# First attention of a four-stage block: causal masks moved from TensorE to VectorE and GpSimd, and the values product moved between two pairs of score products

## The chip, the cores and the metric

One Trainium2 chip; the program runs on one of its cores. The metric is the device time of one execution, in microseconds (us); the kernel before was run three times for it. Engines are named as the profile names them: PE (TensorE products; PEld its weight loads), DVE (VectorE), ACT (ScalarE), POOL (GpSimd) and SP (the queue that issues DMAs). Every engine works through its own instructions in order, and engines wait for each other through semaphores.

## What is computed

The block runs a GRU over `x`, a causal attention over the GRU's states, a second attention over 256 channels and a mixture of experts, with residual sums. The change lies in the first attention alone:

```python
# b = 8 batch rows, T = 256 tokens, d = 512; 32 query heads of 16, 8 key heads
scores = jnp.einsum('bkgtd,bksd->bkgts', qg, k) / jnp.sqrt(hd)
causal = jnp.tril(jnp.ones((T, T), dtype=bool))
scores = jnp.where(causal, scores, -jnp.inf)
attn = jax.nn.softmax(scores, axis=-1)
ctx = jnp.einsum('bkgts,bksd->bkgtd', attn, v)
out = ctx @ Wo + b_out
```

## The kernel before

The stages follow one another; the first attention is `first_attention`. Its work goes by **steps**: a step `Q` is one key head of one batch row, four query heads; `lq` (0 to 7) is the step within its batch row `b` (0 to 7), and two steps make a unit `u`. All order is written out by hand: each engine has its own block with a function `unit(u, l, b0)`. The first two batch rows and the last two are unrolled, the four between run in a loop of two rounds.

Each head is scored twice. `scores` gives q by k into one of two PSUM banks `a_s`, and DVE takes each query's maximum from it (`maxima`), two units ahead of use. POOL splits the maxima into three bf16 parts (`split_max`), PE turns them (`max_turn`), ACT copies them (`max_out`) and SP stores them into rows of `q_st` (`store_max`), so that `scores_t`, the product k by q in one of two banks `a_t`, comes out with the maximum subtracted. ACT takes the exponential into `probs`, and `values` multiplies by `v_st`, with a column of ones for the sum. Every product is causal by blocks: with two blocks of 128 tokens, `a_s` and `a_t` hold 128 and 256 columns, and the two 128x128 blocks on the diagonal get a mask: a product of the identity with a matrix that holds -1e30 above the diagonal, added on PE in the same bank (L958 and L974). That is four mask products a head.

Inside a step PE does heads 0 and 1 (`scores`, then `scores_t`, each), then the rotary swap of a projected tile if there is one (`swapped`), the transposes of an earlier step's output (`turn`), heads 2 and 3, a projection (`project` or, in step 7, `project_v`), the values of the step before (`values(Q - 1)`), and in steps 2 to 5 a quarter of the output projection of the batch row before (`finish`: four transposes in steps 2 and 4, eight 128x512 products in steps 3 and 5). `scores` of head n waits for the maxima of head n-2, `scores_t` for the exponential of head n-2.

Query and key tiles for batch row b+2 are made on the side in batch rows 0 to 5: projected in steps 0, 1, 2, 4 and 6; in the step behind, DVE multiplies by the cosine (`cosine`, behind head 0's maxima) and, after the swap, the sine; POOL adds them (`rotated`), ACT casts a first part (`first_part`, which waits until the buffer's last DMA store has landed), POOL takes the remainder (`remainder`); one step further ACT casts a second part, POOL makes the third (`last_part`) and SP stores all. SP's queue in steps 0 and 1 holds, in order, `store_max`, six key loads (which wait for the values of the last step of the batch row before), query loads, and the store of a tile.

ACT ends a step with `first_part`, the copy of the projected tile (`raw`), and the copy of the finished values (`outputs`).

Of the kernel before, what the change touches and what calls it, by code (L numbers as in the profile page):

```python
# [472 lines left out]
def first_attention(nc, seqT, stage, s_aw, x1, x, rope_swap):  # L473
# [19 lines left out]
    with ExitStack() as ctx:  # L493
# [15 lines left out]
        identb = sb("identb_a", [P, P], BF16)  # L509
        causal_qk = sb("causal_qk", [P, P], BF16)  # L510
        causal_kq = sb("causal_kq", [P, P], BF16)
        q_st = [sb(f"q_st{i}", [ROWS, QH, T], BF16) for i in range(2)]
# [6 lines left out]
        max_rows = [sb(f"max_rows{i}", [3 * PAD, P], BF16) for i in range(2)]  # L519
        probs = [sb(f"probs{i}", [P, PW]) for i in range(8)]  # L520
        o_sb = [sb(f"o_sb{i}", [P, T]) for i in range(2)]
# [22 lines left out]
        s_mt, s_mout = sem("a_mt"), sem("a_mout")  # L544
        s_t, s_exp, s_pv, s_oout = sem("a_t"), sem("a_exp"), sem("a_pv"), sem("a_oout")
        s_misc, s_misc_out, s_rec = sem("a_misc"), sem("a_misc_out"), sem("a_rec")
# [124 lines left out]
        def _(pool):  # L671
            pool.memset(ident[:], 0.0).then_inc(s_id, 1)
            pool.memset(identb[:], 0.0).then_inc(s_id, 1)
            pool.memset(causal_qk[:], 0.0).then_inc(s_id, 1)
            pool.memset(causal_kq[:], 0.0).then_inc(s_id, 1)
# [4 lines left out]
            pool.wait_ge(s_id, 11)  # L680
# [4 lines left out]
            pool.affine_select(out=causal_qk[:], in_=causal_qk[:], compare_op=ALU.is_ge, fill=NEG, base=0,  # L685
                               pattern=[[-1, P]], channel_multiplier=1).then_inc(s_id, 1)
            pool.affine_select(out=causal_kq[:], in_=causal_kq[:], compare_op=ALU.is_ge, fill=NEG, base=0,
                               pattern=[[1, P]], channel_multiplier=-1).then_inc(s_id, 1)
            for i in range(2):
# [16 lines left out]
            def split_max(u, l):  # L706
# [11 lines left out]
                    .then_inc(s_msplit, 1)  # L718

            for n in range(READY + 1):  # L720
                if n < READY:
                    rotated(n, 1, n % 2)
                if n > 0:
                    last_part(n - 1, (n - 1) % 2)
                if n < READY:
                    remainder(n, 1, n % 2)

            def unit(u, l, b0):
                g, b = l % UPB, b0 + l // UPB
                for k in range(2):  # L730
                    lq = 2 * g + k
                    if k == 0 and not (fixed(u) and u == UNITS - 1):
                        split_max(u + 1, l + 1)
# [14 lines left out]

            run_units(pool, unit, lambda: split_max(0, 0))

        @block.scalar
        def _(act):
            act.wait_ge(s_id, 17)

# [45 lines left out]
            def unit(u, l, b0):  # L800
                g, b = l % UPB, b0 + l // UPB
                for k in range(2):
                    lq, Q = 2 * g + k, 2 * u + k
                    old, new, now = tile_of(b, lq, 2), tile_of(b, lq, 1), tile_of(b, lq, 0)
                    for i in range(REP):
                        act.wait_ge(s_t, 4 * Q + i + 1)
                        if i == 0:
                            wait(act, s_pv, Q - 1)
                        nc.scalar.activation(probs[4 * k + i][:], ps_t[i % 2][:, 0:PW], ACT.Exp, scale=SCALE).then_inc(s_exp, 1)
                        if i == 0 and lq in (3, 5) and finishes(b):  # L810
                            turned_context(b, lq)
                        if i == 0 and lq == 0 and not (fixed(b) and b == 0):
                            wait(act, s_pv, 2 * u - 8)
                            v_out(b, l // UPB, ps_p)
                        if i == 1 and old is not None:
                            second_part(old[0], old[1] % 2)
                        if i == 2 and k == 0 and not (fixed(u) and u == UNITS - 1):
                            max_out(u + 1, l + 1)
                    if new is not None:
                        first_part(new[0], new[1] % 2, stored(new[1], new[2]))  # L820
                    if now is not None:
# [10 lines left out]
        def _(dve):  # L832
# [77 lines left out]
        def _(pe):  # L910
            pe.wait_ge(s_id, 17)
            pe.wait_ge(s_aw, 128)
# [30 lines left out]
            def scores(u, l, i):  # L943
# [9 lines left out]
                for a in range(QT):  # L953
                    off = a * P
                    pe.matmul(into[:, off:off + (a + 1) * P], q_st[q][0:NPAIR, h, a * P:(a + 1) * P],
                              k_st[q][0:NPAIR, h // REP, 0:(a + 1) * P], start=True, stop=False, skip_group_check=True)
                    d = off + a * P
                    mm = pe.matmul(into[:, d:d + P], identb[:], causal_qk[:], start=False, stop=True,  # L958
                                   skip_group_check=True)
                mm.then_inc(s_s, 1)  # L960

            def scores_t(u, l, k, i):
# [7 lines left out]
                for a in range(QT):  # L970
                    off = a * T
                    pe.matmul(into[:, off:off + T - a * P], k_st[q][:, h // REP, a * P:(a + 1) * P],
                              q_st[q][:, h, a * P:T], start=True, stop=False, skip_group_check=True)
# [41 lines left out]
            def unit(u, l, b0):  # L1015
                g, b = l % UPB, b0 + l // UPB
                for k in range(2):
                    lq, Q = 2 * g + k, 2 * u + k
                    new, now = tile_of(b, lq, 1), tile_of(b, lq, 0)
                    for i in range(REP):  # L1020
# [15 lines left out]
                    if lq == 7 and not (fixed(b) and b == B - 1):  # L1036
# [1293 lines left out]
```

## Time and profile before

| | |
|---|---|
| median of three runs | 3027.64 us (3026.69 to 3030.28) |
| profiled execution | 3029.49 us, span 3027.7 us |
| busy share of the span | PE 92%, PEld 71%, DVE 62%, ACT 45%, POOL 27% |
| granted TensorE clock, mean of the span | 0.822 of 2.4 GHz |

A busy share is the time in which at least one instruction of the engine ran; products are pipelined, so a busy PE need not run at its best rate: the distance between two starts tells that. The profiled execution is 1.8 us above the median of the runs. The first attention runs from about 1027 us to 1475 us of the span; its eight batch rows stand at 1059.6, 1104.9, 1158.5, 1214.4, 1271.7, 1329.0, 1384.4 and 1424.7 us.

### The profile page before, as it was taken

How to read it: one execution, taken by the hardware profiler on the slowest of the kernel's cores; microseconds unless marked ns; L12 is line 12 of the kernel's file. 1: busy time of each engine (PE TensorE's matmuls, PEld its weight loads, DVE VectorE, ACT ScalarE, POOL GpSimd, SP SyncE). 2: the span in 40 equal slices, each digit the busy share in tenths (PEclk: the TensorE clock that was granted, in tenths of full speed). 3: DMA queues.
4: the chain of work that ended last, by engine and by line, in shares of the span. 5: the costliest groups of instructions: out<-in, count | busy, mean ns of one | idle time of the engine just before them, and what ended most of it. 6: DMA issues, size and time to landing. Idle time of an engine off the chain costs nothing. (4 is left out here: it accounts for less than half of the span.)

```text
span 3027.7 us, 103327 instructions
## 1 busy us (share of the span) xinstructions
PE 2787.8 (92%) x39374; PEld 2154.2 (71%) x39374; DVE 1875.0 (62%) x7148; ACT 1354.1 (45%) x3628; POOL 805.6 (27%) x1787
## 2 busy tenths in 40 slices
PE   7999999999999799899659999998799799999996
PEld 3499999999999676667313333325799799999996
DVE  4377777777777454445457667771642677777774
ACT  3234444344444244445226666664222455555553
POOL 0022222222222332232322121200053344444442
PEclk9955555555555799999869999996899899999998
DMA  3100000000000122222053443423010798998985
GB/s 139 42 1 0 0 0 0 0 0 0 0 0 0 53 76 63 63 65 55 31 108 68 84 84 67 80 37 115 21 51 21 221 240 239 233 243 228 243 236 147
DMA packets 130204, 254.27 MB, mean 84 GB/s; under 512 B 21360, under 2 KB 51824, under 8 KB 126944
## 3 DMA queue, kind: packets, MB, share of 16 engines
q1 hardware_dynamic: 105920, 197.02, 22.5%
q0 software_dynamic: 23104, 49.36, 9.2%
q10 hardware_dynamic: 1056, 6.29, 0.5%
q8 instruction: 70, 1.15, 0.2%
q14 instruction: 54, 0.44, 0.1%
HBM read 197.08 MB, written 58.94 MB: 85 GB/s over the span
## 5 line engine op out<-in xcount | busy, mean ns | idle before, releaser
L1584 PE MATMUL e_gu<-x_hi,gu_hi 128*128 128x256 f32 x1512 | 429.9, 284 | 14.3 <-DVE d_lo L1817 7.2
L1584 PE MATMUL e_gu<-x_hi,gu_lo 128*128 128x256 f32 x1512 | 429.1, 284 | 0.0
L1584 PE MATMUL e_gu<-x_lo,gu_hi 128*128 128x256 f32 x1512 | 427.6, 283 | 0.0
L1410 DVE TENSOR_REDUCE neg_max<-c_s 128x1 f32<-128x512 f32 x512 | 317.8, 683 | 126.8 <-PE c_s L1478 126.0
L1354 ACT ACTIVATE w_stage<-c_t 128x512 f32<-128x512 f32 x512 | 281.3, 597 | 159.9 <-PE c_t L1487 158.9
L434 PE MATMUL ps_r<-h,w_lo 128*128 128x8 f16 x4096 | 332.4, 169 | 0.0
L438 PE MATMUL ps_n<-h,w_hi 128*128 128x16 f16 x4096 | 331.5, 174 | 0.0
L434 PE MATMUL ps_n<-h,w_lo 128*128 128x8 f16 x4096 | 326.7, 168 | 0.0
L438 PE MATMUL ps_z<-h,w_hi 128*128 128x16 f16 x4096 | 317.9, 174 | 0.0
L438 PE MATMUL ps_r<-h,w_hi 128*128 128x16 f16 x4096 | 314.3, 174 | 0.0
L434 PE MATMUL ps_z<-h,w_lo 128*128 128x8 f16 x4096 | 313.1, 168 | 0.0
L224 POOL COPY seqT<-h 128x16 f32 x512 | 116.6, 228 | 669.0 <-DVE h L369 669.0
L1584 PEld LDWEIGHTS e_gu<-x_hi,gu_hi 128*128 128x128 f32 x1512 | 276.4, 183 | 18.4 <-DVE d_lo L1817 7.4
L274 ACT ACTIVATE r<-r_sum 128x16 f32<-128x16 f32 x512 | 110.6, 216 | 377.4 <-DVE r_sum L340 377.4
L1584 PEld LDWEIGHTS e_gu<-x_lo,gu_hi 128*128 128x128 f32 x1512 | 276.5, 183 | 2.0
L1584 PEld LDWEIGHTS e_gu<-x_hi,gu_lo 128*128 128x128 f32 x1512 | 276.3, 183 | 0.0
L434 PEld LDWEIGHTS ps_r<-h,w_lo 128*128 128x128 f16 x4096 | 263.2, 105 | 2.8
L434 PEld LDWEIGHTS ps_n<-h,w_lo 128*128 128x128 f16 x4096 | 262.9, 104 | 0.0
L438 PEld LDWEIGHTS ps_r<-h,w_hi 128*128 128x128 f16 x4096 | 262.8, 104 | 0.0
L438 PEld LDWEIGHTS ps_n<-h,w_hi 128*128 128x128 f16 x4096 | 262.7, 104 | 0.0
L2097 POOL DMA_INDIRECT sums<-seqT,slots x94 | 169.9, 1807 | 333.9 <-DVE seqT L2197 319.6
L438 PEld LDWEIGHTS ps_z<-h,w_hi 128*128 128x128 f16 x4096 | 256.6, 104 | 0.0
(284 smaller groups left out, 7130.7 us busy)
## 6 DMA issues: line engine op xcount, KB each, us to landing
w_stage<-w_gate_up SPq DMA_DIRECT2D x26, 1408.0 KB, 6.3
raw_gu<-w_gate_up SPq DMA_DIRECT2D x23, 1408.0 KB, 6.2
q_st<-q_parts SPq DMA_DIRECT2D x128, 128.0 KB, 2.9
w_stage<-w_down SPq DMA_DIRECT2D x26, 512.0 KB, 7.2
raw_d<-w_down SPq DMA_DIRECT2D x23, 512.0 KB, 7.1
q_parts<-parts SPq DMA_DIRECT2D x32, 192.0 KB, 2.5
q_st<-q_parts SPq DMA_DIRECT2D x32, 192.0 KB, 3.1
q_parts<-parts SPq DMA_DIRECT2D x16, 384.0 KB, 2.6
```

What stands on the lines that cost most here:

```text
L224: pool.tensor_copy(state(t, a), h32[a][:])
L274: nc.scalar.activation(to[a][:], of[a][:], ACT.Sigmoid, scale=1 / WSCALE).then_inc(done[a], 1)
L434: pe.matmul(gate_view(g, c // HC)[:, c % HC, 0, :], w_lo[:, k, cols(g, c)], h16[:, k, 0, :], start=False, stop=False, skip_group_check=True)
L438: return pe.matmul(gate_view(g, c // HC)[:, c % HC, :, :], w_hi[:, k, cols(g, c)], h16[:, k, :, :], start=False, stop=last, skip_group_che ...
L1354: nc.scalar.activation(probs[4 * (k % 2) + i][:], ps_t[i % 2][:], ACT.Exp).then_inc(s_exp, 1)
L1410: nc.vector.tensor_reduce(neg_max[l % 2][:, i:i + 1], ps_s[RING[i]][:], AX_X, ALU.max, negate=True)\
L1584: mm = pe.matmul(into[0:rows, half * TILE:(half + 1) * TILE], a[:, k, off:off + rows], b[:, k, :], start=(k == 0 and n == 0), stop=(k == K ...
L2097: pool.indirect_dma_start(sums, bass.IndirectOffsetOnAxis(ap=token, axis=0), y_sb[t % 2][:, j, :], None, compute_op=ALU.add).then_inc(s_ad ...
```

## The change

The mask products leave PE. On DVE, `maxima` now adds a mask from SBUF (`causal`, f32) while it reduces: `tensor_tensor_reduce` writes the masked scores to `masked` and the negated maximum to `neg_max`. A small `memset` ahead of it takes the wait for the scores. For the transposed scores nothing is masked ahead of the exponential; instead POOL sets the entries above the diagonal of four heads' exponentials to zero with one `affine_select` over 8 blocks of 128x128, in place (`cut`), behind a one-column `tensor_tensor` that takes the wait for the fourth exponential. `values` waits for that cut. In POOL's order the cut of the step before stands at the head of a step, ahead of `split_max` and the tile work. On PE, `values(Q - 1)` moves from the end of step Q to the place between heads 1 and 2, behind `turn`. On ACT, `outputs` moves ahead of `first_part` and `raw`.

```diff
+        causal = sb("causal", [P, PW])
+        masked = [sb(f"masked{i}", [P, PW]) for i in range(2)]
...
+        probs4 = [sb(f"probs{k}", [P, REP, 2 * T]) for k in range(2)]
+        probs = [probs4[i // REP][:, i % REP, 0:PW] for i in range(2 * REP)]
...
+            def cut(Q, k):
+                pool.wait_ge(s_exp, 4 * Q + 4)
+                pool.tensor_tensor(passed[:, k:k + 1], zero[:, 0:1], zero[:, 0:1], ALU.add)
+                blocks = probs4[k][:].rearrange("p r (a q) -> p (r a) q", q=T)[:, :, 0:P]
+                pool.affine_select(out=blocks, in_=blocks, compare_op=ALU.is_ge, fill=0.0, base=0,
+                                   pattern=[[0, QT * REP], [1, P]], channel_multiplier=-1).then_inc(s_cut, 1)
...
                 for k in range(2):
                     lq = 2 * g + k
+                    if not (fixed(u) and 2 * u + k == 0):
+                        cut(2 * u + k - 1, 1 - k)
                     if k == 0 and not (fixed(u) and u == UNITS - 1):
                         split_max(u + 1, l + 1)
...
+                    if not (fixed(u) and Q == 0):
+                        outputs(Q - 1, b - 1 if lq == 0 else b, (lq - 1) % 8)
                     if new is not None:
                         first_part(new[0], new[1] % 2, stored(new[1], new[2]))
                     if now is not None:
                         raw(now[0], now[1], now[1] % 2, ps_p)
-                    if not (fixed(u) and Q == 0):
-                        outputs(Q - 1, b - 1 if lq == 0 else b, (lq - 1) % 8)
...
                     m = neg_max[l % 2]
-                    nc.vector.tensor_reduce(m[:, QT * i:QT * i + 1], ps_s[i % 2][:, 0:P], AX_X, ALU.max, negate=True)
-                    nc.vector.tensor_reduce(m[:, QT * i + 1:QT * i + 2], ps_s[i % 2][:, P:PW], AX_X, ALU.max,
-                                            negate=True).then_inc(s_max, 1)
+                    nc.vector.memset(begun[:, i % 2:i % 2 + 1], 0.0)
+                    for a in range(QT):
+                        cols = slice(a * P, (2 * a + 1) * P)
+                        low = nc.vector.tensor_tensor_reduce(masked[i % 2][:, cols], ps_s[i % 2][:, cols], causal[:, cols], -1.0,
+                                                             -NEG, ALU.add, ALU.min, m[:, QT * i + a:QT * i + a + 1])
+                    low.then_inc(s_max, 1)
...
-                    mm = pe.matmul(into[:, d:d + P], identb[:], causal_qk[:], start=False, stop=True,
-                                   skip_group_check=True)
...
-                    mm = pe.matmul(into[:, off:off + P], identb[:], causal_kq[:], start=False, stop=True,
-                                   skip_group_check=True)
...
             def values(Q, b, lq, q):
-                pe.wait_ge(s_exp, 4 * Q + 4)
+                pe.wait_ge(s_cut, Q + 1)
...
                         if i == 1 and turns(b, lq):
                             turn(Q, b, lq)
+                        if i == 1 and not (fixed(u) and Q == 0):
+                            values(Q - 1, b - 1 if lq == 0 else b, (lq - 1) % 8, (l // UPB - (1 if lq == 0 else 0)) % 2)
...
-                    if not (fixed(u) and Q == 0):
-                        values(Q - 1, b - 1 if lq == 0 else b, (lq - 1) % 8, (l // UPB - (1 if lq == 0 else 0)) % 2)
```

On PE, this is a step 7 before, from the end of head 1 to the values at its end (`a_s` and `a_t` are the scores and the transposed scores, `a_p` the projections, `a_x` the transposes, `a_o` the values):

```order
L972 MATMUL a_t<-q_st,k_st 128x128
L974 MATMUL a_t<-causal_kq,identb_a 128x128
L922 MATMUL a_p<-q_raw,swap 128x256
L1001 MATMUL a_x<-ident_a,o_sb 128x128 x2
L955 MATMUL a_s<-k_st,q_st 128x128
L958 MATMUL a_s<-causal_qk,identb_a 128x128
...
L974 MATMUL a_t<-causal_kq,identb_a 128x128
L927 MATMUL a_p<-w_stage,hb 128x128 x8
L991 MATMUL a_o<-probs,v_st 32x256 x4
L991 MATMUL a_o<-probs,v_st 32x128 x4
```

and the same step with the change:

```order
L985 MATMUL a_t<-q_st,k_st 128x128
L938 MATMUL a_p<-q_raw,swap 128x256
L1012 MATMUL a_x<-ident_a,o_sb 128x128 x2
L1002 MATMUL a_o<-probs,v_st 32x256 x4
L1002 MATMUL a_o<-probs,v_st 32x128 x4
L971 MATMUL a_s<-k_st,q_st 128x128
...
L985 MATMUL a_t<-q_st,k_st 128x128
L943 MATMUL a_p<-w_stage,hb 128x128 x8
L971 MATMUL a_s<-k_st,q_st 128x128
```

The values of the step before (`a_o`) have moved from behind the projection to the place behind the two transposes; behind the projection the scores of the next step now follow at once.

On DVE, a step with a tile before: head 0's maxima, the cosine, head 1's maxima, the sine, and the reciprocal of an earlier step's sums:

```order
L859 TENSOR_REDUCE neg_max<-a_s 128x1
L860 TENSOR_REDUCE neg_max<-a_s 128x1
L842 TENSOR_TENSOR q_cos<-a_p,w_stage 128x256
L859 TENSOR_REDUCE neg_max<-a_s 128x1
L860 TENSOR_REDUCE neg_max<-a_s 128x1
L846 TENSOR_TENSOR q_sin<-a_p,w_stage 128x256
L868 RECIPROCAL rsum<-a_x 128x8
```

and with the change, up to the sine (`begun_a` is the column that the small `memset` writes):

```order
L872 MEMSET begun_a 128x1
L875 ISA masked,neg_max<-a_s,causal 128x128
L875 ISA neg_max 128x1
L875 ISA masked,neg_max<-a_s,causal 128x256
L875 ISA neg_max 128x1
L855 TENSOR_TENSOR q_cos<-a_p,w_stage 128x256
L872 MEMSET begun_a 128x1
L875 ISA masked,neg_max<-a_s,causal 128x128
L875 ISA neg_max 128x1
L875 ISA masked,neg_max<-a_s,causal 128x256
L875 ISA neg_max 128x1
L859 TENSOR_TENSOR q_sin<-a_p,w_stage 128x256
```

The order of the work is the same; ahead of the cosine now stand five instructions in place of two, since each reduction with a mask is two instructions, the pass over the scores and a one-column instruction that writes the maximum out.

## Rows read from the trace of the kernel before

**Rows 1.** Stretches (us; busy us and count; clock): batch row 6, without tile work.

```profile
1384.40:1424.70 40.30, 38.06 (x448) 28.66 (x444) 22.76 (x82) 20.37 (x48) 7.51 (x20) 1.00 0.27 70
```

**Rows 2.** PE in order (start, duration in us): step 7 of batch row 3.

```profile
1262.12 0.23 PE L955 MATMUL a_s<-k_st,q_st 96*128 96x128 bf16 x1
1262.19 0.22 PE L958 MATMUL a_s<-causal_qk,identb_a 128*128 128x128 bf16 x1
1262.25 0.27 PE L955 MATMUL a_s<-k_st,q_st 96*128 96x256 bf16 x1
...
1262.71 0.22 PE L955 MATMUL a_s<-k_st,q_st 96*128 96x128 bf16 x1
...
1263.70 0.69 PE L922 MATMUL a_p<-q_raw,swap 128*128 128x256 f32 x2 [0.26 <-DVE q_cos L842]
...
1264.45 0.22 PE L955 MATMUL a_s<-k_st,q_st 96*128 96x128 bf16 x1
...
1265.60 2.00 PE L927 MATMUL a_p<-w_stage,hb 128*128 128x128 f32 x16
```

**Rows 3.** DVE in order, the same step's first maxima and cosine.

```profile
1262.62 0.29 DVE L859 TENSOR_REDUCE neg_max<-a_s 128x1 f32<-128x128 f32 x1 [2.57 <-PE a_s L958]
1262.83 0.41 DVE L860 TENSOR_REDUCE neg_max<-a_s 128x1 f32<-128x256 f32 x1
1263.16 0.41 DVE L842 TENSOR_TENSOR q_cos<-a_p,w_stage 128x256 f32<-128x256 f32 x1
```

**Rows 4.** POOL groups of the whole run: count, busy us, mean ns, idle before.

```profile
L700 POOL TENSOR_TENSOR q_rest<-q_rot,parts 128x256 f32<-128x256 f32 x40 | 26.8, 669 | 53.8 <-ACT parts L763 53.8
...
L717 POOL TENSOR_TENSOR max_parts<-max_rest,max_parts 128x16 bf16<-128x16 f32 x32 | 7.0, 217 | 2.5
...
L741 POOL COPY hb<-seqT 128x1024 f32 x4 | 4.2, 1040 | 0.0
...
L1744 POOL TENSOR_SCALAR_AFFINE_SELECT before<-before 128x256 f32<-128x256 f32 x1 | 0.5, 504 | 0.0
...
L682 POOL TENSOR_SCALAR_AFFINE_SELECT ident_a<-ident_a 128x128 f32<-128x128 f32 x1 | 0.3, 292 | 2.7 <-DVE k_st L835 2.7
```

**Rows 5.** All engines in order: last score product, the exponentials behind it.

```profile
1242.39 0.22 PE L974 MATMUL a_t<-causal_kq,identb_a 128*128 128x128 bf16 x1
...
1242.73 0.98 ACT L809 ACTIVATE probs<-a_t 128x384 f32<-128x384 f32 x2 [2.19 <-PE a_t L974]
```

**Rows 6.** ACT in order, end of step 1 and start of step 2, batch row 3.

```profile
1227.62 0.40 ACT L763 CAST parts<-q_rot 128x256 bf16<-128x256 f32 x1 [3.85 <-DMA q_parts<-parts]
```

**Rows 7.** PE in order, the eight products of the output projection behind step 3.

```profile
1238.34 3.70 PE L1012 MATMUL a_x<-w_stage,ctxT 128*128 128x512 f32 x8
```

**Rows 8.** PE in order, batch row 6: values at the ends of two bare steps.

```profile
1387.07 0.86 PE L991 MATMUL a_o<-probs,v_st 128*32 128x256 f32 x16
...
1390.48 0.86 PE L991 MATMUL a_o<-probs,v_st 128*32 128x256 f32 x16
```

**Rows 9.** SP's DMA issues, steps 0 and 1 of batch row 3.

```profile
1219.98 2.73 SPq L611 DMA_DIRECT2D k_st<-k_parts  x6
...
1224.35 0.42 SPq L605 DMA_DIRECT2D q_parts<-parts  x1
```

**Rows 10.** PE in order: projection of step 1, swap and projection of step 2, batch row 3.

```profile
1223.08 1.94 PE L917 MATMUL a_p<-seqT,w_stage 128*128 x8
...
1228.88 0.69 PE L922 MATMUL a_p<-q_raw,swap 128*128 128x256 f32 x2 [1.82 <-DVE q_cos L842]
...
1230.84 1.51 PE L917 MATMUL a_p<-seqT,w_stage 128*128 x6
```

**Rows 11.** PE in order, first maxima ahead of unit 0: every second head.

```profile
1048.00 0.23 PE L955 MATMUL a_s<-k_st,q_st 96*128 96x128 bf16 x1 [0.43 <-DVE neg_max L860]
...
1049.17 0.23 PE L955 MATMUL a_s<-k_st,q_st 96*128 96x128 bf16 x1 [0.19 <-DVE neg_max L860]
```

**Rows 12.** PE in order, the swap of step 2, batch row 2.

```profile
1173.37 1.22 PE L922 MATMUL a_p<-q_raw,swap 128*128 128x256 f32 x2 [2.12 <-DVE q_cos L842]
```

More of the change, by code:

```diff
@@ L509, in first_attention @@
         identb = sb("identb_a", [P, P], BF16)
-        causal_qk = sb("causal_qk", [P, P], BF16)
-        causal_kq = sb("causal_kq", [P, P], BF16)
+        causal = sb("causal", [P, PW])
+        masked = [sb(f"masked{i}", [P, PW]) for i in range(2)]
+        begun = sb("begun_a", [P, 2])
         q_st = [sb(f"q_st{i}", [ROWS, QH, T], BF16) for i in range(2)]
@@ L519, in first_attention @@
         max_rows = [sb(f"max_rows{i}", [3 * PAD, P], BF16) for i in range(2)]
-        probs = [sb(f"probs{i}", [P, PW]) for i in range(8)]
+        probs4 = [sb(f"probs{k}", [P, REP, 2 * T]) for k in range(2)]
+        probs = [probs4[i // REP][:, i % REP, 0:PW] for i in range(2 * REP)]
+        passed = sb("passed", [P, 2])
         o_sb = [sb(f"o_sb{i}", [P, T]) for i in range(2)]
@@ L544, in first_attention @@
         s_mt, s_mout = sem("a_mt"), sem("a_mout")
-        s_t, s_exp, s_pv, s_oout = sem("a_t"), sem("a_exp"), sem("a_pv"), sem("a_oout")
+        s_t, s_exp, s_cut, s_pv, s_oout = (sem("a_" + n) for n in ("t", "exp", "cut", "pv", "oout"))
         s_misc, s_misc_out, s_rec = sem("a_misc"), sem("a_misc_out"), sem("a_rec")
@@ L673, in _ @@
             pool.memset(identb[:], 0.0).then_inc(s_id, 1)
-            pool.memset(causal_qk[:], 0.0).then_inc(s_id, 1)
-            pool.memset(causal_kq[:], 0.0).then_inc(s_id, 1)
+            pool.memset(causal[:], 0.0).then_inc(s_id, 1)
             for i in range(2):
@@ L679, in _ @@
             pool.memset(zero[:], 0.0).then_inc(s_id, 1)
-            pool.wait_ge(s_id, 11)
+            pool.wait_ge(s_id, 10)
             for m in (ident, identb):
@@ L683, in _ @@
                                    pattern=[[-1, P]], channel_multiplier=1).then_inc(s_id, 1)
-            pool.affine_select(out=causal_qk[:], in_=causal_qk[:], compare_op=ALU.is_ge, fill=NEG, base=0,
+            pool.affine_select(out=causal[:, 0:P], in_=causal[:, 0:P], compare_op=ALU.is_ge, fill=NEG, base=0,
                                pattern=[[-1, P]], channel_multiplier=1).then_inc(s_id, 1)
-            pool.affine_select(out=causal_kq[:], in_=causal_kq[:], compare_op=ALU.is_ge, fill=NEG, base=0,
-                               pattern=[[1, P]], channel_multiplier=-1).then_inc(s_id, 1)
+            pool.affine_select(out=causal[:, T:PW], in_=causal[:, T:PW], compare_op=ALU.is_ge, fill=NEG, base=0,
+                               pattern=[[-1, P]], channel_multiplier=1).then_inc(s_id, 1)
             for i in range(2):
@@ L749, in _ @@
             run_units(pool, unit, lambda: split_max(0, 0))
+            cut(2 * UNITS - 1, 1)
         @block.scalar
         def _(act):
-            act.wait_ge(s_id, 17)
+            act.wait_ge(s_id, 16)
             def raw(n, j, i, bank):
@@ L808, in unit @@
                             wait(act, s_pv, Q - 1)
-                        nc.scalar.activation(probs[4 * k + i][:], ps_t[i % 2][:, 0:PW], ACT.Exp, scale=SCALE).then_inc(s_exp, 1)
+                        nc.scalar.activation(probs[4 * k + i], ps_t[i % 2][:, 0:PW], ACT.Exp, scale=SCALE).then_inc(s_exp, 1)
                         if i == 0 and lq in (3, 5) and finishes(b):
@@ L910, in _ @@
         def _(pe):
-            pe.wait_ge(s_id, 17)
+            pe.wait_ge(s_id, 16)
             pe.wait_ge(s_aw, 128)
@@ L954, in scores @@
                     off = a * P
-                    pe.matmul(into[:, off:off + (a + 1) * P], q_st[q][0:NPAIR, h, a * P:(a + 1) * P],
-                              k_st[q][0:NPAIR, h // REP, 0:(a + 1) * P], start=True, stop=False, skip_group_check=True)
-                    d = off + a * P
-                    mm = pe.matmul(into[:, d:d + P], identb[:], causal_qk[:], start=False, stop=True,
-                                   skip_group_check=True)
+                    mm = pe.matmul(into[:, off:off + (a + 1) * P], q_st[q][0:NPAIR, h, a * P:(a + 1) * P],
+                                   k_st[q][0:NPAIR, h // REP, 0:(a + 1) * P], start=True, stop=True, skip_group_check=True)
                 mm.then_inc(s_s, 1)
@@ L971, in scores_t @@
                     off = a * T
-                    pe.matmul(into[:, off:off + T - a * P], k_st[q][:, h // REP, a * P:(a + 1) * P],
-                              q_st[q][:, h, a * P:T], start=True, stop=False, skip_group_check=True)
-                    mm = pe.matmul(into[:, off:off + P], identb[:], causal_kq[:], start=False, stop=True,
-                                   skip_group_check=True)
+                    mm = pe.matmul(into[:, off:off + T - a * P], k_st[q][:, h // REP, a * P:(a + 1) * P],
+                                   q_st[q][:, h, a * P:T], start=True, stop=True, skip_group_check=True)
                 mm.then_inc(s_t, 1)
```

## The prediction

> **What bounds the kernel now.** I read the busy time of the engines by stretches first, one stretch for each batch row of the first attention. PE is the busiest engine there: in batch row 6, which has no tile work, 38.1 of 40.3 us, against 22.8 for DVE, 20.4 for ACT and 7.5 for POOL [rows 1]. A busy PE may still be waiting inside, so next PE's own order. A head is eight products; its first score product starts at 1262.12 and the next head's at 1262.71, so a head takes 0.59 us, and a mask product 0.06 (1262.19 to 1262.25) [rows 2]. Four masks are 0.23 us of a head, so a head without them takes 0.36. There are 256 heads: 1024 mask products by 0.0575 are 59 us, the ceiling of the gain.
>
> Then the question which wait ends last in a step. In step 7 the swap product starts 1.58 us behind the first score product, though heads 0 and 1 take only 1.18: PE idles until DVE has multiplied by the cosine [rows 2]. DVE's order shows why: head 0's maxima start at +0.50, take 0.54 for their two reductions, and the cosine at +1.04 stands behind them [rows 3]. Steps 4 and 6 have the same wait with the residual addition (`finish`) in the cosine's place. So the first pair of heads in most steps is paced by DVE, the second pair by PE. ACT and POOL wait more than they work; what matters of them is how late they are, not how busy.
>
> **The change, part by part.** *Second pair of heads:* two heads by 0.23 are 0.46 us off PE a step, wherever nothing else is late.
>
> *First pair.* The score products of head 0 end two masks (0.12) earlier, so DVE can start at +0.38. What it then does is not in the trace: a small memset, two passes with a mask, two instructions that write a maximum. From a 128-column and a 256-column reduction (0.21 and 0.33 from start to start, 0.12 for 128 columns more) a reduction has a fixed part of 0.09 [rows 3]. If a pass streams at the rate of a reduction and each of the three short ones costs the fixed part, a head's maxima take 0.54 + 3 x 0.09 = 0.81. At the low end the short ones cost nothing (0.54); at the high end each of the five waits for the end of the one before, 0.29 + 0.41 + 3 x 0.17 = 1.2, with 0.17 an estimate from 0.09 and the 0.08 by which a 0.29-long reduction outlasts its 0.21. I take 0.80, near the rows of its own kind. The Trainium skill (VectorE: DVE Perf Modes, Two Vector instructions with no wait between them) says that an operation with an accumulator output is two instructions and that neither is held back while the operands lie in the same quadrant; by that the figure would be the 0.81. DVE is then 0.26 - 0.12 = 0.14 later at the cosine than now, the swap moves to +1.72, and the first pair loses 0.14 where PE alone would give back 0.46. A step with a swap or a residual addition gains 0.46 - 0.14 = 0.32.
>
> *The cut on POOL.* An `affine_select` takes 292 ns for 128 columns and 504 for 256: 1.66 ns a column and 0.08 fixed [rows 4]. 1024 columns make 1.78 us. Low bound: a POOL copy of 1024 columns, 1.04; high bound: the rate of a two-input POOL operation, (669 - 217) / 240 = 1.9 ns a column, 2.1 us [rows 4]. I take 1.78, as the operation is the same. Its one-column companion costs about 0.2 (a 16-column one takes 217 ns).
>
> *When the values can start.* Call T the moment at which PE has issued head 3 of a step. The exponential follows 0.34 us behind the start of the last product, 0.12 of it hand-over, and two exponentials take 0.98 [rows 5]. Heads 2 and 3 come closer together than that, so both are done at T + 0.9 (T + 1.1 in even steps, where a copy for the maxima stands between). Hand-over 0.1, companion 0.2, cut 1.78, hand-over 0.1: the values may start at **T + 3.1**. Now they wait for exponentials of a step earlier and never stand. In a step with a new tile the cut stands, in POOL's order, behind the remainder (0.67), which waits for `first_part` (0.40), which now stands on ACT behind `outputs` (about as long as `first_part`, 0.3 from start to start) [rows 4, 6]: **T + 4.2**.
>
> PE arrives at the values behind the work at the step's end (projection 1.9, output products 3.5, or nothing) and the next first pair: 2.5 with a swap (1.72, and 0.75 for swap and turn, 1263.70 to 1264.45), somewhat less with a residual addition, 0.9 with neither (two heads and the turn) [rows 2, 7].
>
> Batch rows 1 to 5. Behind step 0, 2, 4, 5 or 6 PE arrives at T + 4.4 to 5.7, against a cut at 3.1 to 4.3: covered. That is steps 1, 3, 5, 6 and 7, 5 x 0.32 = 1.6 us. Step 4 has its cut behind a `first_part` that waits some 2 us for a DMA store, and keeps nothing. Step 0: project_v (1.9) and a bare first pair (0.9) make T + 2.8 against 4.2, so 4.2 + 0.8 of values + 0.75 of a second pair = 5.75 between the ends of two steps, where now it is a bare step's 3.41 (1387.07 to 1390.48) [rows 8] and 1.9: -0.45. Step 2: in step 1 `first_part` waits 3.85 us on ACT for the store of a tile [rows 6], which SP issues 4.4 us behind the start of its key loads [rows 9]; PE waits 1.8 for the swap, and the ends of steps 1 and 2 are 7.76 apart (1223.08 to 1230.84) [rows 10]. With the change the values that release the key loads come in mid-step, but `split_max` now stands behind the cut and `store_max` leads SP's queue, so the store comes only about 0.2 earlier: `first_part` starts at T + 4.3, the swap at T + 5.6, PE reaches the values at T + 6.3, but POOL only then takes remainder and cut: 4.3 + 0.4 + 0.1 + 0.67 + 0.2 + 1.78 + 0.1 = T + 7.5. With 0.8 + 0.75 the step is 9.05: -1.3. One batch row: 1.6 - 0.45 - 1.3 = -0.15, five of them -0.8; the loop's one back edge, where PE stands anyway, hides a step 0 and returns about 0.8. Together **0**.
>
> Batch row 0 has no output projection, so nothing covers the ends of steps 3 and 5: values at T + 4.2 or, behind a DMA store, 5.9 make these steps 5.8 and 7.5 long, 2.3 longer than a bare step and 1.8 longer than one that already waits for that store; four others give 1.3, the next step 0 costs 0.5. **-3.3**.
>
> Batch rows 6 and 7 have no tiles. A bare step takes 3.41 now; then it takes 3.1 + 0.8 + 0.7 = 4.6, -1.15. Steps 1, 2 and 7 of row 6 are -3.4, steps 4 and 6 +0.8, the rest -0.4: **-3.0**. Row 7: steps 1 and 2 -2.3, step 7 -1.6 (its scores alone are half as long), the last values behind their cut -1.4, the rest +0.9: **-4.4**.
>
> First maxima. Two units of maxima stand ahead of unit 0, two heads in 1.17 us, 0.585 each, paced by DVE [rows 11]. At 0.80, 14 x 0.215: **-3.0**.
>
> Clock. After a 2.12 us wait the swap of batch row 2 takes 1.22 us, where after 1.82 us in row 3 it takes 0.69 [rows 10, 12]: the array is then at the lower of its two levels, and the rest of that step was about 1.5 us longer. The new waits are of this length, about 2 us in some ten bare steps and 3 in five steps 2. Between 0 and 15 us; I take **-5**.
>
> Sum: 3.3 + 3.0 + 4.4 + 3.0 + 5 = 18.7 us slower. Against the profiled execution's 3029.5 that is 3048; the median of the runs stands 1.85 below it, so 3046.
>
> **Rivals.**
>
> *A cheap cut.* If the select streams at the copy's 1.04 us, 0.75 comes off each of some 22 waits (bare steps, steps 0 and 2, the end): 16 us, and with half the clock loss about 2 us remain: 3029, no difference. For it: one input, one output, like the copy. Against: two sizes of the operation itself. The Trainium skill (GPSIMD Engine Reference, Performance pitfalls) gives compare-and-select bodies 2.03 cycles an element, 1.03 when unrolled; at 1.2 GHz the first is an estimate of 1.7 ns, and the rows' 1.66 agrees with it.
>
> *The gain comes through.* The values wait is mostly hidden and DVE's short instructions cost nothing (0.54): a covered step gains 0.58 rather than 0.32 (35 x 0.26 = 9), the first maxima lose nothing (3), the cut is at its low end (16) and the clock holds (5): 33 us better than the sum, 3013. It takes the other side from the point at which waits and DVE together are 19 us cheaper than I have them. For it: PE is the busiest engine by far.
>
> *DVE becomes the bound.* At 1.2 a head the covered steps lose another 0.4 each (35 x 0.4 = 14) and the first maxima 14 x 0.4 = 6: 3066. For it: five instructions where there were two, of a kind with no row.
>
> **How the numbers follow.** Chances: the forecast 0.50, cheap cut 0.15, gain through 0.20, DVE bound 0.15. Its own range is 3034 to 3060 (clock 0 to 15, cut up to 2.1). The range over the cases, 3011 to 3064, leaves out the far halves of the gain and of the DVE case. A measurement of this kernel can tell about 0.2% (6 us) from no change. Faster by more than that: the gain and a third of the cheap cut, 0.25. Within: 0.13. Slower: 0.62.
>
> **What would show it.** In the profile after: the values (`a_o`) wait in bare steps for POOL's `probs`, with a mean near 2 us; the cut's group has 64 instructions near 1.78 us; two heads of the first maxima are 1.6 us apart; the swap starts about 1.7 behind the first score product in covered steps, and step 2's values stand for the cut. Batch rows 1 to 5 keep their length, rows 0, 6 and 7 grow by 3 to 5 us each. I am wrong if the cut comes in well under 1.3 us, if a DVE head is far from 0.8, or if the clock falls for longer.

## The result and the profile after

The changed kernel takes **3018.05 us**, the median of seven runs (3015.47 to 3021.62); the kernel before, run beside it, 3027.64 (seven runs). The ratio is 0.9969, with a 95% interval of 0.996 to 0.9979: 9.6 us faster, where the forecast was 18 slower. The profiled execution after took 3015.47 us, the fastest of the seven and 14.0 less than the one before.

The page's totals first. PE does 38350 instructions for 39374, so all 1024 mask products are gone; its busy time falls from 2787.8 to 2736.8, by 51 of the 59 us that the forecast gave as the ceiling. The run gained 9.6.

```profile
PE 2736.8 (91%) x38350; PEld 2090.0 (69%) x38350; DVE 1883.6 (63%) x7916; ACT 1339.0 (44%) x3628; POOL 884.7 (29%) x1914
```

Where the time lies is read by stretches that end at the same products in both kernels: the first score product, the first transposed score, then the start of `project_v` in step 7 of batch rows 0, 5 and 6, then the last output product. The lines are thus the first maxima, batch row 0, rows 1 to 5, row 6, row 7. The columns are start:end, length, busy time of PE, PEld, DVE, ACT and POOL with their counts, the granted clock as a share of 2.4 GHz, DMA. The kernel before:

```profile
1046.82:1059.57 12.75, 7.63 (x69) 4.10 (x70) 9.84 (x34) 2.91 (x6) 5.32 (x14) 0.91 0.17 49
1059.57:1102.19 42.62, 39.88 (x414) 32.06 (x415) 23.06 (x82) 22.01 (x54) 14.56 (x27) 0.95 0.29 80
1102.19:1381.67 279.48, 256.94 (x2473) 193.34 (x2471) 132.05 (x461) 122.85 (x311) 84.09 (x166) 0.98 0.24 64
1381.67:1422.00 40.33, 38.09 (x448) 28.67 (x445) 22.86 (x83) 20.67 (x50) 8.14 (x21) 1.00 0.25 64
1422.00:1471.02 49.02, 42.88 (x434) 28.44 (x431) 16.46 (x58) 21.78 (x52) 4.92 (x13) 0.97 0.07 20
```

And after:

```profile
1045.88:1058.83 12.95, 7.43 (x35) 2.32 (x36) 10.12 (x85) 2.90 (x6) 5.32 (x14) 0.62 0.17 48
1058.83:1104.81 45.98, 35.48 (x305) 25.42 (x305) 24.07 (x171) 19.91 (x54) 23.09 (x41) 0.88 0.28 71
1104.81:1368.06 263.25, 222.46 (x1833) 153.76 (x1831) 139.38 (x941) 113.87 (x311) 132.23 (x245) 0.95 0.27 69
1368.06:1405.92 37.86, 31.86 (x319) 20.10 (x317) 23.82 (x179) 18.38 (x50) 17.81 (x36) 1.00 0.26 68
1405.92:1455.63 49.71, 38.64 (x321) 21.64 (x319) 17.17 (x110) 20.12 (x52) 15.96 (x31) 0.93 0.07 20
```

The first maxima are 0.2 us longer, row 0 3.4 longer, rows 1 to 5 16.2 shorter, row 6 2.5 shorter, row 7 0.7 longer. The values of step 6 now stand ahead of `project_v` and not behind it, so row 0 holds one values product (0.8 us) more than before and row 7 one less: like for like, row 0 is 2.6 longer and row 7 1.5. In row 6 PE is idle for 6.0 of 37.86 us, where it was for 2.2 of 40.33: part of what PE gave up came back as waits.

The covered step first, step 7 of row 3 on PE (start, duration; compare [rows 2]):

```profile
1257.61 0.33 PE L971 MATMUL a_s<-k_st,q_st 96*128 96x128 bf16 x2
1259.09 0.69 PE L938 MATMUL a_p<-q_raw,swap 128*128 128x256 f32 x2 [0.65 <-DVE q_cos L855]
1259.93 0.86 PE L1002 MATMUL a_o<-probs,v_st 128*32 128x256 f32 x16
1260.72 0.34 PE L971 MATMUL a_s<-k_st,q_st 96*128 96x128 bf16 x2
1261.40 0.77 PE L943 MATMUL a_p<-w_stage,hb 128*128 128x128 f32 x5
```

The swap stands 1.48 behind the first score product, not the forecast's 1.72 (1.58 before), and two heads of the second pair take 0.68. DVE in the same step shows why (compare [rows 3]):

```profile
1257.98 0.29 DVE L875 CUSTOM_DVE_ANT_0 masked<-a_s,causal 128x128 f32<-128x128 f32 x1 [1.30 <-issue]
1258.19 0.08 DVE L875 DVE_READ_ACCUMULATOR2_ANT neg_max<- 128x1 f32 x1
1258.19 0.42 DVE L875 CUSTOM_DVE_ANT_0 masked<-a_s,causal 128x256 f32<-128x256 f32 x1
1258.54 0.08 DVE L875 DVE_READ_ACCUMULATOR2_ANT neg_max<- 128x1 f32 x1
1258.54 0.42 DVE L855 TENSOR_TENSOR q_cos<-a_p,w_stage 128x256 f32<-128x256 f32 x1
```

From the first pass to the cosine are 0.56 us. The write of a maximum has 0.08 of its own, but the instruction behind it starts at the same moment (1258.19, 1258.54); the memset lies beside a pass. A head costs DVE 0.56, where the plain reductions cost 0.54 and the forecast said 0.80.

POOL's groups of the first attention (count, busy us, mean ns; compare [rows 4]): 64 cuts of 1.09 us, not 1.78.

```profile
L727 POOL TENSOR_SCALAR_AFFINE_SELECT probs<-probs 128x1024 f32<-128x1024 f32 x64 | 70.0, 1094 | 0.0
...
L725 POOL TENSOR_TENSOR passed<-zero 128x1 f32<-128x1 f32 x64 | 12.5, 195 | 57.3 <-ACT probs L822 57.3
```

Bare steps on PE, the values of batch row 6 (compare [rows 8]): they do wait for the cut, 0.4 to 0.6 us and not 2, and a step takes 3.73 and 3.57 where it took 3.41.

```profile
1371.35 0.86 PE L1002 MATMUL a_o<-probs,v_st 128*32 128x256 f32 x16 [0.40 <-POOL probs L727]
1375.08 0.86 PE L1002 MATMUL a_o<-probs,v_st 128*32 128x256 f32 x16 [0.56 <-POOL probs L727]
1378.65 0.86 PE L1002 MATMUL a_o<-probs,v_st 128*32 128x256 f32 x16 [0.41 <-POOL probs L727]
```

Step 2 of row 3, in order PE, ACT and POOL. ACT's first part still stands for the store, the swap behind it 2.54 us, and POOL's remainder and cut come only then:

```profile
1220.33 1.94 PE L933 MATMUL a_p<-seqT,w_stage 128*128 x8
...
1225.49 0.69 PE L938 MATMUL a_p<-q_raw,swap 128*128 128x256 f32 x2 [2.54 <-DVE q_cos L855]
1226.62 1.51 PE L1002 MATMUL a_o<-probs,v_st 128*32 128x256 f32 x16 [0.22 <-POOL probs L727]
1228.06 0.50 PE L971 MATMUL a_s<-k_st,q_st 96*128 96x128 bf16 x2
...
1229.42 1.94 PE L933 MATMUL a_p<-seqT,w_stage 128*128 x7
```

```profile
1224.22 0.40 ACT L776 CAST parts<-q_rot 128x256 bf16<-128x256 f32 x1 [2.89 <-DMA q_parts<-parts]
```

```profile
1224.70 0.67 POOL L702 TENSOR_TENSOR q_rest<-q_rot,parts 128x256 f32<-128x256 f32 x1 [4.71 <-ACT parts L776]
...
1225.47 1.10 POOL L727 TENSOR_SCALAR_AFFINE_SELECT probs<-probs 128x1024 f32<-128x1024 f32 x1
```

The stretch from that swap to the next projection, and step 7 beside it (columns as above): behind the wait the granted clock is 0.62, in step 7 it is 1.00.

```profile
1225.49:1229.42 3.93, 3.71 (x29) 2.28 (x30) 1.96 (x14) 0.98 (x4) 3.23 (x8) 0.62 0.02 4
1255.83:1261.40 5.57, 4.92 (x47) 3.67 (x45) 3.51 (x25) 2.44 (x8) 3.20 (x4) 1.00 0.36 89
```

Last, the waits of PE in the first attention (from 1040 us to 1480 us: us in total, times, longest):

```profile
PE a_p L938 <- DVE q_cos L855: 27.6, 30, 3.4
...
PE a_o L1002 <- POOL probs L727: 15.9, 18, 5.4
PE a_x L1012 <- DVE x L896: 11.9, 14, 0.9
PE a_s L971 <- DVE neg_max L875: 4.4, 17, 0.6
```

Before, the swap waited 15.1 us in 30 waits, the turn 6.8 in 14, the scores 1.9 in 8, and no values waited for POOL. The four grew by 36.0 us (12.5, 5.1, 2.5 and 15.9): of the 51 us of work that left PE, that much is now waiting.

### The profile page after: what moved, and what is told of

It is laid out like the page before. It is cut to its first block and busy times, and to the rows that moved or that the text cites. A ratio compares the mean times of both kernels' runs of the same rounds, so it can differ in the third digit from the quotient of the medians.

```text
span 3013.4 us, 102190 instructions
## 1 busy us (share of the span) xinstructions
PE 2736.8 (91%) x38350; PEld 2090.0 (69%) x38350; DVE 1883.6 (63%) x7916; ACT 1339.0 (44%) x3628; POOL 884.7 (29%) x1914
## 3 DMA queue, kind: packets, MB, share of 16 engines
q8 instruction: 63, 1.03, 0.2%
## 5 line engine op out<-in xcount | busy, mean ns | idle before, releaser
L434 PEld LDWEIGHTS ps_z<-h,w_lo 128*128 128x128 f16 x4096 | 256.6, 104 | 0.0
```

Source lines behind the costliest of these rows:

```text
L434: pe.matmul(gate_view(g, c // HC)[:, c % HC, 0, :], w_lo[:, k, cols(g, c)], h16[:, k, 0, :], start=False, stop=False, skip_group_check=True)
```

## The experiments

Each kernel was timed in five rounds against the kernel before on the same chip; a ratio is to that.

**The forecast's price of the cut.** A second select behind the cut, into a scratch buffer, which the values wait for as well:

```diff
                 pool.affine_select(out=blocks, in_=blocks, compare_op=ALU.is_ge, fill=0.0, base=0,
-                                   pattern=[[0, QT * REP], [1, P]], channel_multiplier=-1).then_inc(s_cut, 1)
+                                   pattern=[[0, QT * REP], [1, P]], channel_multiplier=-1)
+                pool.affine_select(out=spare[k][:], in_=causal[:, None, 0:P].broadcast_to((P, 5, P)), compare_op=ALU.is_ge,
+                                   fill=0.0, base=0, pattern=[[0, 5], [1, P]], channel_multiplier=-1).then_inc(s_cut, 1)
```

> The changed kernel with a second select of 640 columns behind each cut, into a scratch buffer, so that the values wait for both: a cut of about 1.78 us, the forecast's price, in place of the 1.09 that the trace after shows. Theory 1 (the forecast's structure holds and its prices were wrong): the 18 waits of PE for the cut grow by 0.7 each, 12.6 us, and some covered ones begin to stand: 10 to 16 us slower than the changed kernel, near 3031. Theory 2 (the waits for the cut cost little, as other work is late as well, and the time comes from elsewhere): under 5 us slower.

3038.14 us, ratio 1.0035 (1.0023 to 1.0046): 20 us slower than the changed kernel. Its group and PE's waits:

```profile
L731 POOL TENSOR_SCALAR_AFFINE_SELECT spare<-causal 128x640 f32<-128x640 f32 x64 | 48.1, 751 | 0.0
```

```profile
PE a_o L1006 <- POOL spare L731: 29.9, 26, 5.2
```

The values' waits grow by 14.0 us, to 26 of them, and PE's busy time over the whole run by 4.9 with the same instructions. Theory 2 falls. Theory 1 has the direction, but the 20 us lie above its 10 to 16.

**The forecast's price of a DVE head.** One more instruction ahead of each head's passes:

```diff
                     nc.vector.memset(begun[:, i % 2:i % 2 + 1], 0.0)
+                    nc.vector.tensor_tensor(spare_v[i % 2][:], causal[:, 0:150], causal[:, 0:150], ALU.add)
```

> The changed kernel with one more DVE instruction a head (150 columns into a scratch buffer) behind the memset, so that a head's maxima take about 0.80 us, the forecast's price, in place of the 0.56 that the trace after shows. Theory 1 (prices): some 35 steps with a swap or a residual addition lose 0.24 each, 8.4 us, and 14 heads of the first maxima 3.4: 9 to 14 us slower than the changed kernel, near 3030. Theory 2 (DVE does not set the pace): under 4 us slower.

3044.59 us, ratio 1.0057 (1.0043 to 1.007): 26.5 us slower than the changed kernel, twice what theory 1 said. A head takes 0.80 (1265.11 to 1265.91), as meant:

```profile
1265.11 0.32 DVE L875 TENSOR_TENSOR spare_v<-causal 128x150 f32<-128x150 f32 x1 [2.50 <-issue]
...
1265.91 0.68 DVE L899 TENSOR_TENSOR x<-a_x,x 128x512 f32 x1
```

```profile
PE a_p L941 <- DVE q_cos L857: 33.8, 30, 3.0
PE a_s L974 <- DVE neg_max L878: 19.5, 43, 1.3
PE a_x L1015 <- DVE x L899: 17.2, 14, 2.5
PE a_o L1005 <- POOL probs L729: 8.8, 13, 2.1
```

Of what the waits grew by, 6.2 us stand at the swap and 5.3 at the turn, behind the residual addition, where the forecast had looked for it. 15.1 stand at the scores, which wait for the maxima of two heads earlier: some 3.4 of them in the first maxima (16.38 us, 12.95 in the changed kernel), which the forecast had too, and 11.7 where heads 2 and 3 run late into the next step, which it had not. 7.1 come back at the values, whose cut is then ready.

**Both prices at once.**

> The changed kernel with both prices of the forecast put in: the select of 640 columns behind each cut and the DVE instruction of 150 columns ahead of each head's maxima. Theory 1 (the forecast's sum is right at its own prices): about its own figure, 3040 to 3052. Theory 3 (its sum also took too few steps or too small a loss for each, since the cut's price alone cost 20 us and DVE's alone 26): the two add up, 3058 to 3068. Theory 4 (they hide each other, since a step waits for the later of the two): 3044 to 3050 at most, with less than 8 us over the DVE price alone.

3064.65 us, ratio 1.013 (1.0112 to 1.0148). 20.1 and 26.5 make 46.6 over the changed kernel; it is 46.6. Theory 3: they add. At its own two prices the forecast should have said 38 us slower than before, not 18.7. By the stretches above, this kernel is 3.6, 9.3, 9.4, 7.1 and 9.1 us longer than before (first maxima, row 0, rows 1 to 5, row 6, row 7), where the forecast had 3.0, 3.3, nothing, 3.0 and 4.4, and 5 for the clock in all of them.

**DVE's mask alone, and POOL's mask alone.** The first takes out the cut and puts the mask of the transposed scores back on PE; the second puts the other mask back on PE and the plain reductions on DVE:

```diff
-                    mm = pe.matmul(into[:, off:off + T - a * P], k_st[q][:, h // REP, a * P:(a + 1) * P],
-                                   q_st[q][:, h, a * P:T], start=True, stop=True, skip_group_check=True)
+                    pe.matmul(into[:, off:off + T - a * P], k_st[q][:, h // REP, a * P:(a + 1) * P],
+                              q_st[q][:, h, a * P:T], start=True, stop=False, skip_group_check=True)
+                    mm = pe.matmul(into[:, off:off + P], identb[:], causal_kq[:], start=False, stop=True,
+                                   skip_group_check=True)
...
-                pe.wait_ge(s_cut, Q + 1)
+                pe.wait_ge(s_exp, 4 * Q + 4)
```

> The changed kernel without the cut: the mask of the transposed scores is added on PE again, the values wait for the fourth exponential alone; the mask of the scores stays on DVE, the values stay between the pairs. Theory 1 (prices): two masks less a head give 0.23 in the second pair of all 64 steps, 15 us, and some 0.1 in the first pair, and nothing stands for POOL: 12 to 20 us faster than before, so faster than the changed kernel. Theory 2 (the masks of both kinds pay alike and the cut costs little): about half of the changed kernel's gain, 3 to 7 us faster than before.

> The changed kernel with the mask of the scores added on PE again and a plain maximum on DVE; the cut on POOL and the place of the values stay. Theory 1 (prices): 15 us from the mask products of the second pairs, less about 16 us that PE stands for the cut and some 5 for the steps behind a late store: no difference from before, 3023 to 3034. Theory 2: about half of the changed kernel's gain, 3 to 7 us faster than before.

DVE's alone: 3016.82 us, ratio 0.9956 (0.9942 to 0.9969), which the changed kernel (0.9969) can't be told from. POOL's alone: 3026.47, ratio 0.9991 (0.9982 to 1.0), no difference from before. Theory 1 has POOL's right; DVE's is 11 us faster than before by the medians, just below its 12 to 20 (13 by the ratio), but not shown faster than the changed kernel, as it said. Beside DVE's mask the cut takes 512 mask products off PE and, where it stands, gives nothing that these runs can show.

**The place of the values.** In the changed kernel back at the end of the step, and in the kernel before moved between the pairs (both with ACT's copy):

```diff
-                        if i == 1 and not (fixed(u) and Q == 0):
-                            values(Q - 1, b - 1 if lq == 0 else b, (lq - 1) % 8, (l // UPB - (1 if lq == 0 else 0)) % 2)
...
+                    if not (fixed(u) and Q == 0):
+                        values(Q - 1, b - 1 if lq == 0 else b, (lq - 1) % 8, (l // UPB - (1 if lq == 0 else 0)) % 2)
                     if 2 <= lq <= 5 and finishes(b):
```

> The changed kernel with the values back at the end of the step, and the copy of the values back behind the first part and the projected tile. Theory 1 (the cut's waits are what the change pays): in a bare step the values come some 0.7 us later, so the 0.4 to 0.6 that they stand there are gone, and behind a projection they never stand: 4 to 12 us faster than the changed kernel, 3006 to 3014. Theory 2 (the earlier place is what gains, since it lets the key loads go earlier): 5 us or more slower than the changed kernel, 3023 or more.

> The kernel before with nothing changed but the place of the values (between the pairs) and of the copy of the values on ACT; all masks stay on PE. Theory 1: the values wait for nothing at either place, so no difference from before, within 4 us of 3028. Theory 2 (the place is what gains): most of the 9.6 us, 3018 to 3022.

At the end: 3019.26 us, ratio 0.9964 (0.9951 to 0.9978), no difference from the changed kernel. Both theories miss. The waits for the cut are gone, as theory 1 had it, but others have come:

```profile
PE a_p L938 <- DVE q_cos L855: 29.1, 30, 3.5
...
PE a_m L992 <- POOL max_parts L719: 8.9, 9, 2.0
...
PE a_o L1002 <- POOL probs L727: 1.1, 1, 1.1
```

`max_turn` now comes earlier in its step and waits for `split_max`, which stands behind the cut on POOL. The earlier place alone: 3034.66, ratio 1.0014 (1.0005 to 1.0023), a little slower, the opposite of theory 2; theory 1's "no difference" is near. POOL's mask alone (0.9991) differs from this kernel by the cut, and the intervals lie apart: there the cut does pay, 0.2%, about what the earlier place costs.

With the earlier place alone row 0 takes 46.91 us for 42.62 before, 4.3 more. 0.8 of that is the values product ahead of the mark. 2.0 are two projections at a lower granted clock: step 0's takes 2.69 for 2.09 from its start to the next product's (0.66 for 0.85), and step 4's, behind waits of PE of 1.6 and 1.0 us, 3.28 for 1.87 (0.54 for 1.00). 0.9 stands between the projections of steps 2 and 4, where ACT's first part waits 2.63 us for the store and not 2.05; the rest lies behind step 4's projection. So the changed kernel's loss in row 0 need not come from the cut alone: with DVE's mask alone there is no cut, and row 0 takes the same 45.98 us.

**The cut ahead of the remainder, and the projected tile ahead of the first part.** Two orders, on POOL and then on ACT as well:

```diff
-                    if not (fixed(u) and 2 * u + k == 0):
-                        cut(2 * u + k - 1, 1 - k)
...
+                    cut(2 * u + k, k)
                     if new is not None:
                         remainder(new[0], new[1], new[1] % 2)
...
-                    if new is not None:
-                        first_part(new[0], new[1] % 2, stored(new[1], new[2]))
                     if now is not None:
                         raw(now[0], now[1], now[1] % 2, ps_p)
+                    if new is not None:
+                        first_part(new[0], new[1] % 2, stored(new[1], new[2]))
```

> The changed kernel with one thing moved on POOL: the cut of a step stands at the end of that step ahead of the remainder, not behind it at the head of the next step, so that it no longer waits for ACT's first part, which waits for a DMA store. Theory 1 (what the change still pays is the cut behind a late first part): the 5.4 us wait of batch row 0 and the cut's share of step 2 go: 4 to 10 us faster than the changed kernel. Theory 2 (step 2 is paced by the swap, which waits for the projected tile behind the same first part, and so nothing but batch row 0 gains): 2 to 5 us faster.

> As the one with the cut ahead of the remainder, and on ACT the copy of the projected tile stands ahead of the first part that waits for the store. Theory 1: the swap of steps 2 and 4 no longer waits for that store, 2.5 us in five steps 2 and less in others: 8 to 15 us faster than with the cut's move alone. Theory 2 (the store is then waited for one step later, by the remainder and the sums behind it): under 3 us faster than it.

The first: 3011.17 us, ratio 0.9936 (0.9922 to 0.9949), better than the changed kernel by 7 us in the medians and 10 in the ratios; the values' waits for POOL fall from 15.9 us to 6.1, and the swap still waits 29.4. Theory 1. With both orders: **3000.82**, ratio 0.9899 (0.9884 to 0.9914), the fastest of all, 10 us better still; step 2 of row 3 no longer stands for the store, and the projections of steps 1 and 2 are 7.00 apart (1211.88 to 1218.88) where they were 9.09; of what is left, 1.09 is `max_turn` waiting for `split_max`:

```profile
1211.88 1.94 PE L931 MATMUL a_p<-seqT,w_stage 128*128 x8
...
1215.14 0.69 PE L936 MATMUL a_p<-q_raw,swap 128*128 128x256 f32 x2 [0.65 <-DVE q_cos L853]
...
1218.46 0.26 PE L990 MATMUL a_m<-identb_a,max_parts 128*96 128x128 bf16 x1 [1.09 <-POOL max_parts L719]
...
1218.88 1.94 PE L931 MATMUL a_p<-seqT,w_stage 128*128 x8
```

**What that order is worth without the rest.** ACT's order in the kernel before (masks on PE); the same with DVE's mask alone; and both orders with the values back at the end (and their copy on ACT between the projected tile and the first part).

> The kernel before with one thing moved on ACT: the copy of the projected tile ahead of the first part that waits for the store. Theory 1 (the late store costs the kernel before as well, through the swap): of its 15 us of waits of the swap some 9 go: 5 to 10 us faster than before. Theory 2 (the move pays only with the cut on POOL): within 2 us of before.

> The kernel with DVE's mask alone (no cut, the mask of the transposed scores on PE), and on ACT the copy of the projected tile ahead of the first part. Against the kernel with the cut ahead of the remainder and the same order on ACT (3000.8). Theory 1 (a cut that is not held up by the store pays its mask products): at least 5 us slower than that one, 3005 to 3010. Theory 2 (the cut costs in waits what it brings): within 3 us of it, 2998 to 3004.

> The kernel with the cut ahead of the remainder and the projected tile ahead of the first part, with the values back at the end of the step. Theory 1 (the earlier place costs a wait for the cut in batch rows 0, 6 and 7, and in rows 1 to 5 it paid only through the late store, which no longer holds anything up): 4 to 8 us faster than the 3000.8 of the same kernel with the values between the pairs. Theory 2 (the earlier place pays in rows 1 to 5 by itself): within 3 us of it, or slower.

In the kernel before: 3023.03 us, ratio 0.9991 (0.9982 to 1.0). The swap's waits fall from 15.1 us to 7.1, as theory 1 had it, but the time hardly follows, some 3 us where it said 5 to 10; in its profiled execution rows 1 to 5 are 6.6 us shorter than before, and the first maxima, at a granted clock of 0.59, 1.5 longer. With DVE's mask alone: 3005.78, ratio 0.993 (0.9917 to 0.9944). Against the fastest kernel's 0.9899 the cut, once nothing holds it up, is worth 0.3% (9 us) by the ratios and 5.0 us by the medians, which were not taken side by side: theory 1, by the medians at the edge of its 5 us. With the values at the end: 3008.95, ratio 0.9945 (0.9932 to 0.9959), slower than between the pairs: theory 2. `max_turn` there waits 14.6 us in 14 waits for `split_max`, against 6.4 in 7, so the earlier place covers that wait.

## Why the prediction was wrong, step by step

The step that failed is the pair of prices. The **cut** was put at 1.78 us by the slope of the same operation between 128 and 256 columns (1.66 ns a column); it takes 1.09. Its slope at this size, from 640 columns (751 ns) to 1024 (1094), is 0.89 ns. The nearest row in size was the copy of 1024 columns, 1.04 us [rows 4], which the forecast kept as a low bound and a rival with a chance of 0.15. The **DVE head** was put at 0.80 by giving each short instruction the fixed part of a reduction; it takes 0.56.

With the measured prices the forecast's own sum comes out near the result: 18.7 less 35 x 0.24 (8.4), less 14 heads' 3.0 and less 22 x 0.69 for the cut (15.2) is 7.9 us faster, against 9.6. That agreement hides a second error. At the forecast's prices the kernel measured 38 us slower than before, not 18.7. The DVE price was multiplied with the waits behind the swap, the residual addition and the first maxima, which grew by 14.9 us in the run with that price, and not with those of the scores inside the steps, two heads on, which grew by 11.7 more; 7.1 came back at the values. The cut's price cost 20 us, where 22 waits by 0.69 and half the clock term are 17.7.

Three figures of the forecast do not follow from its own terms: T + 4.2 comes to about 4.4, a step of 4.6 is 1.19 and not 1.15 longer than one of 3.41, and with no loss of clock the low end of its own range is 3041 and not 3034. None of them turns the sign.

Point by point:

- *Second pair of heads, 0.46:* right; step 7 ends 5.57 behind step 6 where it was 6.14 (1255.83 to 1261.40, before 1259.46 to [rows 2]'s 1265.60), 0.57 less, 0.46 of it and 0.10 from the swap.
- *First pair, a loss of 0.14:* wrong sign, a gain of 0.10.
- *Step 2, -1.3:* right in size (9.09, 1220.33 to 1229.42, for 7.76 [rows 10]) and wrong in make-up. With the cheaper cut its working would have given 8.36, with the values at T + 6.8. They start at T + 6.3 (1226.62, T being 1220.33), but they and the second pair behind them take 1.44 and 1.36 from start to start, where step 7 shows 0.79 and 0.68. The granted clock there was 0.62, a loss that the forecast had booked under clock.
- *Step 0, -0.45:* wrong; from row 2's step 7 to row 3's step 0 are 4.84 us (1209.87 to 1214.71) where 5.30 were, a gain of 0.46.
- *Rows 1 to 5, nothing:* 16.2 us gained, the largest miss. The prices turn it: with both put in, these rows take 288.86 us, 9.4 longer than before, so even at its own prices it was not nothing.
- *Row 0, -3.3:* -3.4, or -2.6 like for like, and near by luck. Its step 4 does wait 5.4 us for a cut behind a late first part, and with the cut ahead of the remainder the row takes 43.95. But the kernel with DVE's mask alone, which has no cut and its values in the same place, takes 45.98 as well, and at the forecast's prices the row takes 51.88.
- *Row 6, -3.0:* +2.5.
- *Row 7, -4.4:* -0.7, or -1.5 like for like.
- *First maxima, -3.0:* -0.2, two heads apart by 1.13.
- *Clock, -5:* not isolated. In rows 1 to 5 the changed kernel's 1833 products were busy 222.46 us at a clock of 0.95, and the same 1833 in the fastest kernel 216.13 at 0.99, so some 6 us there is an estimate of what its waits cost in clock.

Of the rivals, "the gain comes through" came nearest, and for most of its reasons: DVE's short instructions cost nothing, the cut is at its low end, a covered step gains 0.57 (its figure was 0.58), and most values do not wait (18 of 64 do, 15.9 us). The clock did not hold, as it had it: from 0.95 it fell to 0.88 in row 0, and from 0.98 to 0.95 in rows 1 to 5.

The Trainium skill (VectorE: DVE Perf Modes, Two Vector instructions with no wait between them) says that an operation with an accumulator output is two instructions, and that neither is held while their operands start in the same quadrants as those before; the trace shows neither held (the read and the next pass start at 1258.19, before the first pass ends), and the second at no time of its own on the path. The Trainium skill (GPSIMD Engine Reference, Performance pitfalls) gives compare-and-select bodies 2.03 cycles an element, which the forecast read, and 1.03 unrolled; at 1.2 GHz the second is an estimate of 0.86 ns, and the slope of 0.89 is nearest to that.

Still open: why the store in row 0 lands later when the values stand between the pairs, and what the clock costs in each row.

## What to carry to other kernels

Price an unseen size by the row nearest in size as well as by the row of its own kind; where they differ by 0.7 us in a step that is repeated 64 times, that difference decides the sign (the cut's alone: 0.9969 or 1.0035), and here the row nearest in size was the right one. When an engine gets slower by a little on every item, multiply with every wait on its results, the waits of two items later too, not with the one wait that stands in the profile today. And before work is moved onto an engine, look at what that engine's queue holds ahead of it: beside DVE's mask the same cut showed no gain behind a wait for a DMA store, and 5 to 9 us with the orders on POOL and ACT changed.

## What the hardware showed unasked

The instruction that writes a maximum out lasts 83 ns (the mean of 512) and, in the step shown, delays nothing behind it. The select's cost is far from one line: 292 ns for 128 columns, 504 for 256 [rows 4], 751 for 640 and 1094 for 1024. And the first maxima differ in what the granted clock costs them. With the masks on PE they took 12.75 us at 0.91 in the kernel before and 14.29 at 0.60 in the one with the values moved alone: two heads are 1.17 us apart [rows 11], and 1.43 there where the clock is 0.50. In the changed kernel, where DVE paces them and PE is busy 7.43 of 12.95 us, two heads are 1.13 apart at 0.94 and 1.24 at 0.50, so the clock shows less.
